# Zeroed bf16 products at the start in place of fp32 transposes, and the second bias's broadcast moved to another queue, in a fused ViT block

## The chip, the cores and the metric

The kernel runs on one core of a Trainium2 chip. The metric is the device time of one execution in microseconds (us), the median of several runs. All loads and stores of HBM are part of it.

## The reference

A block of a vision transformer for 32 images, cut to what matters here:

```
tokens = patches(x) @ W.T + b            # 32 images, 36 patches of 768 numbers, 256 out
h = concat(cls, tokens) + pos            # 32 x 37 tokens of 256
paths = sigmoid(h @ Wp + bp)             # 8 heads, depth 5
sim = cumprod(agree(paths_q, paths_k)).sum(-1) / 5
h = layernorm(h + (softmax(causal(sim)) @ (h @ Wv)) @ Wo)
y = silu((ln(h) * gamma + beta) @ dequant(fc1) + fc1_bias)
h = layernorm(h + 0.5 * (y @ dequant(fc2) + fc2_bias))
```

All of it is in fp32. The 1184 tokens stand one after the other; the last layernorm's result is the output.

## The kernel before, in words

Each engine has its own instruction list, written out by hand, and semaphores tie the lists together. TensorE (PE) runs nearly without a pause: patch products of one chunk of 8 images, then for each of eleven tiles of three images the projection, the scores, the weighing, and between them the feed-forward products of earlier tokens.

What matters here is the beginning. The patches are in four chunks. Chunk 0 comes with the token weights in the tile `first`, cut in four loads: half 0 of channel 0 (`first[:, 0, 0]`, 272 KB) and channel 1 (544 KB) on SyncE's queue (SP), half 1 of channel 0 (272 KB) and channel 2 (544 KB) on ScalarE's queue (ACT). This is so before and after the change. Chunks 1 to 3 (`xT`), the projection's weights (`wvp`), `wo`, and the feed-forward weights and scales (`q1`, `s1`, `q2`, `s2`) follow on SP's queue. Behind its part of `first`, ACT's queue has the columns of small vectors, three small loads of `bp`, and a broadcast of `fc2_bias` to 128 partitions (`b2`, 128 KB, L613).

PE begins with `keep_busy` (L375): twelve transposes of the identity into `bank_z`, whose results nobody reads. Then it turns a row of weights (L380, read by VectorE alone), and waits for `first_half_in[0]`, then `first_half_in[1]` in `first_products` (L387), then for channel 1 and for channel 2 in `more_products` (L393). Next come three products of chunk 1 (L405, `project`), and then `values_and_signs(0)` (L420 to L422), which waits for `wvp`. Each fp32 product of `first` shows as two records in the profile.

GpSimd (POOL) scales `b2` to `b2_quarter` (L354) behind the subset products of tile 1; `carry_over` (L339) adds it. `norm_powers(0)` and `carry_over(0)` are in the same loop at a = 1, `carry_over(1)` at a = 2.

Of the kernel before, what the change touches and what calls it, by code (L numbers as in the profile page):

```python
# [8 lines left out]
BF16 = mybir.dt.bfloat16  # L9
# [6 lines left out]
def vit_block(nc, first_in, patches_in, columns_in, wvp_in_rows, bp, wo_in_rows, fc1_q, fc1_scales, fc2_q, fc2_scales,  # L16
              fc2_bias, out):

    B, T, D = out.shape
    NP = T - 1  # L20
    LATER, C, _, KC, CP = patches_in.shape
    CHUNKS = LATER + 1
    KT = C * KC
# [17 lines left out]

    KEEP_BUSY = 12
    FIRST = NTOK % 128
    OUTS = 1 + NTOK // 128
    PAIR = 2 * 128
# [23 lines left out]
    def there(t):  # L71
        return 0 <= t < TILES

    def width(b):
        return 128 if b else FIRST
# [4 lines left out]
    def tokens_of(b):  # L80
        return slice(first_token(b), first_token(b) + width(b))
# [8 lines left out]
    with ExitStack() as ctx:  # L90
        def sb(name, shape, dt=F32):
            return ctx.enter_context(nc.sbuf_tensor(name, shape, dt))

        def ps(name, shape):
            return ctx.enter_context(nc.psum_tensor(name, shape, F32))

        def sem(name):
            return ctx.enter_context(nc.semaphore(name))
# [5 lines left out]
        bank_z = ps("bank_z", [128, 512])  # L104


        ident = sb("ident", [128, 128])
        allowed = sb("allowed", [128, IT, T])
        ones_keys = sb("ones_keys", [128, DH])
# [51 lines left out]
        b2 = sb("b2", [128, D])  # L161
# [14 lines left out]
        columns_in_sem, bias_in, b2_in = sem("columns_in_sem"), sem("bias_in"), sem("b2_in")  # L176
        wvp_in, wo_in = sem("wvp_in"), sem("wo_in")
        q1_in, q2_in, s1_in, s2_in = sem("q1_in"), sem("q2_in"), sem("s1_in"), sem("s2_in")
        ident_set, weight_set, consts, bias_step = sem("ident_set"), sem("weight_set"), sem("consts"), sem("bias_step")
        b2_ready = sem("b2_ready")  # L180
        weight_psum, weight_ready, posb_step, cls_ready = sem("weight_psum"), sem("weight_ready"), sem("posb_step"), sem("cls_ready")
        tok_psum, hT_ready = sem("tok_psum"), sem("hT_ready")
        dequant = sem("dequant")
# [46 lines left out]
        @block.sync  # L230
        def _(sp):
            def patch_block(chunk, c):
                sp.dma_start(xT[:, chunk - 1, c], patches_in[chunk - 1, c]).then_inc(x_in[chunk - 1][c], 16)

            sp.dma_start(first[:, 0, 0], first_in[0, :, 0]).then_inc(first_half_in[0], 16)
            sp.dma_start(first[:, 1], first_in[1]).then_inc(first_in_sem[0], 16)
            for c in range(C):
                patch_block(1, c)
            sp.dma_start(wvp[:], wvp_in_rows).then_inc(wvp_in, 16)
            for chunk in (2, 3):  # L240
                for c in range(C):
                    patch_block(chunk, c)
            sp.dma_start(wo[:], wo_in_rows).then_inc(wo_in, 16)
            sp.dma_start(q1[:], fc1_q).then_inc(q1_in, 16)
            sp.dma_start(s1[:].rearrange("p g n -> p (g n)"),
                         fc1_scales.rearrange("(o g) n -> o (g n)", o=1).broadcast_to([128, G1 * F])).then_inc(s1_in, 16)
            sp.dma_start(q2[:], fc2_q).then_inc(q2_in, 16)
            sp.dma_start(s2[:].rearrange("p g n -> p (g n)"),
                         fc2_scales.rearrange("(o g) n -> o (g n)", o=1).broadcast_to([128, G2 * D])).then_inc(s2_in, 16)
            for b in range(OUTS):  # L250
                sp.wait_ge(fin_ready, b + 1)
                sp.dma_start(out_flat[tokens_of(b), :], fin[b % 2][0:width(b), :]).then_inc(stored[b % 2], 16)
            sp.wait_ge(stored[0], 16 * ((OUTS + 1) // 2))
            sp.wait_ge(stored[1], 16 * (OUTS // 2))

        @block.gpsimd
        def _(pool):
# [54 lines left out]
            def subset_products(t):  # L312
                n = rows(t)
                pool.wait_ge(signs_ready, t + 1)
                pool.tensor_tensor(signs[0:n, :, 0], signs[0:n, :, 2], signs[0:n, :, 3], ALU.mult).then_inc(pairs_step, 1)  # L315
                s3 = signs[0:n, :, 4:5].broadcast_to([n, H, 2])
                pool.tensor_tensor(signs[0:n, :, 8:10], signs[0:n, :, 5:7], s3, ALU.mult).then_inc(pairs_step, 1)
                pool.wait_ge(pairs_step, 3 * t + 2)
                s5 = signs[0:n, :, 6:7].broadcast_to([n, H, 2])
                s4_s34 = signs[0:n, :, 5:11].rearrange("p h (a s) -> p h a s", s=3)[:, :, :, 0]  # L320
                pool.tensor_tensor(signs[0:n, :, 10:12], s4_s34, s5, ALU.mult).then_inc(pairs_step, 1)  # L321

            def norm_powers(b):
                w = width(b)
                pool.wait_ge(var3_ready, b + 1)
                pool.tensor_tensor(rstd3[0:w, :], var3[0:w, :], exponents[0:w, :], ALU.pow).then_inc(rstd3_ready, 1)  # L326

            def carry_over(b):
                w = width(b)
                pool.wait_ge(rstd3_ready, b + 1)  # L330
                pool.tensor_tensor(undo[0:w, :], rstd3[0:w, 0:1], rstd3[0:w, 2:3], ALU.mult).then_inc(carry_step, 1)
                pool.wait_ge(n2_ready, b + 1)
                pool.wait_ge(carry_step, 3 * b + 1)
                if b > 3:
                    pool.wait_ge(res_ready, b - 3)
                pool.tensor_scalar(carry[b % 4][0:w, :], n2[b % 2][0:w, :], undo[0:w, 0:1], 1.0, ALU.mult,
                                   ALU.mult).then_inc(carry_step, 1)
                pool.wait_ge(carry_step, 3 * b + 2)
                pool.tensor_tensor(carry[b % 4][0:w, :], carry[b % 4][0:w, :], b2_quarter[0:w, :], ALU.add).then_inc(carry_step, 1)  # L339

            def final_power(b):
                w = width(b)
                pool.wait_ge(fmv_ready, b + 1)
                pool.tensor_tensor(fvar[0:w], fmv[0:w, 1:2], quarter_eps[0:w], ALU.add).then_inc(fvar_ready, 1)  # L344
                pool.wait_ge(fvar_ready, b + 1)
                pool.tensor_tensor(frstd[0:w], fvar[0:w], half_power[0:w], ALU.pow).then_inc(frstd_ready, 1)  # L346

            subset_products(0)
            for a in range(LAST + 1):
                if there(a + 1):  # L350
                    subset_products(a + 1)
                if a == 0:
                    pool.wait_ge(b2_in, 16)
                    pool.tensor_scalar(b2_quarter[:], b2[:], 0.25, 1.0, ALU.mult, ALU.mult).then_inc(b2_ready, 1)  # L354
                    pool.wait_ge(b2_ready, 1)
                if a in SECOND_HALF_AT:
                    final_power(SECOND_HALF_AT[a])
                if a == FIRST_SUM_AT:
                    final_power(0)
                if a in BOTH_HALVES_AT:  # L360
                    final_power(BOTH_HALVES_AT[a])
                if a in OUT_AT:
                    norm_powers(OUT_AT[a])
                    carry_over(OUT_AT[a])
# [6 lines left out]
        def _(pe):  # L371
            mm = pe.matmul

            def keep_busy():
                for i in range(KEEP_BUSY):  # L375
                    pe.transpose(bank_z[:, (i % 4) * 128:(i % 4 + 1) * 128], ident[:], ident[:])  # L376

            def turn_weights_of_subsets():
                pe.wait_ge(weight_set, 5)
                pe.transpose(bank_w[:, 0:1], weight_row[:].rearrange("o i a b -> o (i a b)"),  # L380
                             ident[0:1, 0:1]).then_inc(weight_psum, 1)
# [143 lines left out]
            def feed_forward_out(b, q):  # L525
# [11 lines left out]
                    last = mm(z_bank(b)[0:w, 0:D], act2[:, f, in_pair(b)], w2[:, f, :], start=(f == 0), stop=(f == FB - 1))  # L537
                last.then_inc(z_psum, 1)

            pe.wait_ge(ident_set, 2)  # L540
            keep_busy()
            turn_weights_of_subsets()
            first_products()
            more_products(1)
# [61 lines left out]
        def _(act):  # L606
# [3 lines left out]
            act.wait_ge(bias_step, 1)  # L610
            for part in range(PARTS):
                act.dma_start(bias_f[32 * part:32 * part + 1], bp.rearrange("(o n) -> o n", o=1)).then_inc(bias_in, 16)
            act.dma_start(b2[:], fc2_bias.rearrange("(o n) -> o n", o=1).broadcast_to([128, D])).then_inc(b2_in, 16)  # L613
            act.preload_act_table(ACT.Exp)

            def signs_of(t):
# [80 lines left out]
        def _(dve):  # L697
# [99 lines left out]
            def second_weights(q):  # L797
# [3 lines left out]
                stt(out=w2[:, groups, :], in0=q2[:, groups, :], scalar=-ZERO_POINT, in1=s2[:, groups, :], op0=ALU.add,  # L801
                    op1=ALU.mult).then_inc(dequant, 1)

            dve.wait_ge(ident_set, 2)
            for i in range(4):
                some = slice(32 * i, 32 * (i + 1))
# [107 lines left out]
```

## Time and profile before

| | |
|---|---|
| median of 3 runs | 146.7 us (146.66 to 146.86) |
| the profiled execution's own time | 147.15 us |
| its span, first to last instruction | 145.4 us |
| PE busy | 139.2 us, 96% |
| mean granted TensorE clock over the span | 0.993 |
| HBM read, written | 9.26 MB, 1.21 MB |

The span leaves 1.75 us of the profiled execution outside it, at launch and end. The profiled execution is 0.45 us longer than the median of the unprofiled runs, so differences are worked out within the profile and then taken off the median.

### The profile page before, as it was taken

To read this page: it belongs to the slowest core of one execution; us is meant where nothing else is said; L and a number is where in the kernel's file an instruction comes from. 1 tells how busy PE (TensorE), PEld (TensorE's weight loads), DVE (VectorE), ACT (ScalarE), POOL (GpSimd) and SP (SyncE) were. 2 spreads that over 40 slices of the span, in tenths; PEclk is the share of its full clock that TensorE was granted. 3 is DMA by queue.
4 is the path that set the end of the run, shared out by engine and by line. 5 is a ranking of instruction groups with operands and counts; after the bars stand their busy time and mean duration, and the time that the engine had idled before them with its cause. 6 is when DMAs were issued, how large, how long until landed. Compare 5 with 4: busy or idle time off the path is not lost.

```text
span 145.4 us, 2692 instructions
## 1 busy us (share of the span) xinstructions
PE 139.2 (96%) x1028; PEld 110.2 (76%) x1028; DVE 72.9 (50%) x146; ACT 56.1 (39%) x124; POOL 48.0 (33%) x125
## 2 busy tenths in 40 slices
PE   6999999999999999999999999999999999999970
PEld 6777767756769776788787778878888878788850
DVE  2202244739879467771295976129684056420241
ACT  0300142324266483764764176475074512235000
POOL 6030121327063064750272175027342033620022
PEclk9999999999999999999999999999999999999997
DMA  4999999100000000001000100100010000110011
GB/s 162 390 240 410 431 430 424 65 0 5 0 2 0 0 9 0 14 0 36 0 0 5 36 0 5 36 0 0 0 41 21 15 0 0 41 36 0 0 38 36
DMA packets 4386, 10.64 MB, mean 73 GB/s; under 512 B 630, under 2 KB 1942, under 8 KB 3862
## 3 DMA queue, kind: packets, MB, share of 16 engines
q1 hardware_dynamic: 3792, 9.46, 17.0%
q10 hardware_dynamic: 582, 1.01, 2.4%
q8 instruction: 8, 0.13, 0.4%
q14 instruction: 4, 0.03, 0.1%
HBM read 9.26 MB, written 1.21 MB: 72 GB/s over the span
## 4 chain that ended last, share of the span: by engine, by line
PE 92%; DVE 4%; POOL 1%; issue 1%; POOLq 0%
PE bank_s L505 22%; PE bank_z L537 19%; PE bank_z L405 10%; PE bank_p L420 5%; PE bank_s L442 4%; PE bank_w L457 3%; PE bank_p L421 3%; PE bank_o L476 3%; PE bank_o L477 3%; PE bank_w L461 3%; PE bank_w L537 2%; PE bank_o L483 2%; PE bank_w L405 2%; PE bank_z L376 2%; PE bank_p L430 2%; DVE w L795 2%
## 5 line engine op out<-in xcount | busy, mean ns | idle before, releaser
L505 PE MATMUL bank_s<-hnT,w 128*128 128x256 f32 (+1 forms) x160 | 32.9, 364 | 0.0
L505 PEld LDWEIGHTS bank_s<-hnT,w 128*128 128x128 f32 x160 | 28.7, 190 | 3.8 <-ACT hnT L666 0.4
L537 PE MATMUL bank_z<-w,act 128*128 128x256 f32 x128 | 30.0, 381 | 0.0
L537 PEld LDWEIGHTS bank_z<-w,act 128*128 128x128 f32 x128 | 23.5, 190 | 3.0
L656 ACT ACTIVATE act<-bank_s,columns_sb 128x256 f32<-128x256 f32 (+1 forms) x40 | 16.1, 454 | 18.5 <-PE bank_s L505 18.5
L326 POOL TENSOR_TENSOR rstd<-var,exponents 128x3 f32<-128x3 f32 (+1 forms) x10 | 8.7, 871 | 36.6 <-DVE var L755 36.5
L742 DVE RECIPROCAL recip<-bank_w 128x222 f32<-128x222 f32 (+1 forms) x11 | 16.4, 1494 | 1.0 <-PE bank_w L461 1.0
L405 PE MATMUL bank_z<-xT,first 128*128 128x288 f32 x60 | 16.4, 415 | 0.0
L638 ACT ACTIVATE phi_q<-bank_p 128x222 f32<-128x222 f32 (+1 forms) x11 | 3.9, 351 | 27.4 <-PE bank_p L430 27.4
L749 DVE BATCH_NORM_STATS2 stats<-bank_o 128x6 f32<-128x256 f32 (+1 forms) x10 | 4.3, 430 | 17.8 <-PE bank_o L477 17.7
L405 PEld LDWEIGHTS bank_z<-xT,first 128*128 128x128 f32 x60 | 10.9, 190 | 3.0
L648 ACT ACTIVATE probs<-bank_s 111x888 f32<-111x888 f32 (+1 forms) x11 | 9.8, 888 | 6.7 <-PE bank_s L442 6.6
L737 DVE TENSOR_TENSOR probs<-probs,allowed 111x888 f32<-111x888 f32 (+1 forms) x11 | 11.5, 1047 | 1.4 <-ACT probs L648 1.4
L666 ACT ACTIVATE hnT<-bank_o,columns_sb 128x128 f32<-128x128 f32 (+1 forms) x20 | 7.9, 452 | 11.1 <-PE bank_o L483 11.1
L344 POOL TENSOR_TENSOR fvar<-fmv,quarter_eps 128x1 f32<-128x1 f32 (+1 forms) x10 | 1.9, 188 | 27.9 <-DVE fmv L783 27.9
L764 DVE TENSOR_SCALAR n<-bank_o,mv,rstd 128x256 f32<-128x256 f32 (+1 forms) x10 | 5.4, 542 | 8.6 <-POOL rstd L326 8.6
L315 POOL TENSOR_TENSOR signs<-signs 111x8 f32<-111x8 f32 (+1 forms) x11 | 4.3, 389 | 15.8 <-ACT signs L623 15.8
L775 DVE SCALAR_TENSOR_TENSOR res<-bank_z,carry 128x256 f32<-128x256 f32 x8 | 3.4, 422 | 12.1 <-PE bank_z L537 10.7
L321 POOL TENSOR_TENSOR signs<-signs 111x16 f32<-111x16 f32 (+1 forms) x11 | 8.0, 725 | 0.9
L420 PE MATMUL bank_p<-wvp,hT 128*111 128x296 f32 (+1 forms) x22 | 8.1, 452 | 0.0
L339 POOL TENSOR_TENSOR carry<-carry,b_quarter 128x256 f32<-128x256 f32 (+1 forms) x10 | 7.2, 724 | 0.8
L790 DVE TENSOR_SCALAR fin<-res,fmv,frstd 128x256 f32<-128x256 f32 (+1 forms) x10 | 4.1, 411 | 6.7 <-POOL frstd L346 6.6
(102 smaller groups left out, 192.8 us busy)
## 6 DMA issues: line engine op xcount, KB each, us to landing
xT<-in_patches SPq DMA_DIRECT2D x9, 288.0 KB, 9.2
q<-in_fc_q SPq DMA_DIRECT2D x2, 1024.0 KB, 13.7
s<-in_fc_scales SPq DMA_DIRECT2D x2, 1024.0 KB, 15.6
out<-fin SPq DMA_DIRECT2D x9, 128.0 KB, 1.7
first<-in_first SPq DMA_DIRECT2D x1, 544.0 KB, 4.5
first<-in_first ACTq DMA_DIRECT2D x1, 544.0 KB, 7.0
wvp<-in_wvp SPq DMA_DIRECT2D x1, 296.0 KB, 8.8
first<-in_first SPq DMA_DIRECT2D x1, 272.0 KB, 3.2
```

The source lines that it names most:

```text
L321: pool.tensor_tensor(signs[0:n, :, 10:12], s4_s34, s5, ALU.mult).then_inc(pairs_step, 1)
L326: pool.tensor_tensor(rstd3[0:w, :], var3[0:w, :], exponents[0:w, :], ALU.pow).then_inc(rstd3_ready, 1)
L339: pool.tensor_tensor(carry[b % 4][0:w, :], carry[b % 4][0:w, :], b2_quarter[0:w, :], ALU.add).then_inc(carry_step, 1)
L405: last = mm(token_bank(chunk, e)[:, 0:CP], weights_of(c, ih, e), patches_of(chunk, c, ih), start=(k == 0), stop=(k == KT - 1))
L420: mm(bank_p[0:n, 0:D + HD], hT[:, 0, columns(t)], wvp[:, 0, :], start=True, stop=False)
L505: last = mm(block[:, i], w1[:, e, f * 128:(f + 1) * 128], hnT[p % 2][:, e, 0:n], start=(e == 0), stop=(e == E2 - 1))
L537: last = mm(z_bank(b)[0:w, 0:D], act2[:, f, in_pair(b)], w2[:, f, :], start=(f == 0), stop=(f == FB - 1))
L648: act.activation(probs[0:n, :, :, 0:n], scores[:, :, :, 0:n], ACT.Exp, scale=1.0 / DEPTH).then_inc(exp_ready, 1)
L656: last = act.activation(act2[:, f, 0:pair_width(p)], hidden_block(p, j)[:, i], ACT.Silu, bias=b1_col[:, f:f + 1])
L666: last = act.activation(hnT[b // 2 % 2][:, e, in_pair(b)], bank_o[:, e * 128:e * 128 + w], ACT.Identity, scale=gamma_col[:, e:e + 1], bias ...
L737: tt(by_head, by_head, keep.broadcast_to([n, H, n]), ALU.mult).then_inc(probs_ready, 1)
L742: dve.reciprocal(recip[:, :, 0:n], by_group(bank_w[:, HG * R:2 * HG * R], n)).then_inc(recip_ready, 1)
```

## The change

Four edits:

- `keep_busy` issues ten bf16 products of a zeroed tile `warm` (128 x 256) in place of twelve fp32 transposes of the identity. It waits for `warm_set`, and not for the identity any more.
- VectorE (DVE) zeroes `warm` ahead of everything else.
- The broadcast of `fc2_bias` leaves ACT's queue and stands on SP's queue behind `wo`.
- POOL scales it one loop step later.

The four loads of `first` stay where they were.

```diff
-    KEEP_BUSY = 12
+    KEEP_BUSY = 10
+    WARM = 256
...
+        warm = sb("warm", [128, WARM], BF16)
...
             sp.dma_start(wo[:], wo_in_rows).then_inc(wo_in, 16)
+            sp.dma_start(b2[:], fc2_bias.rearrange("(o n) -> o n", o=1).broadcast_to([128, D])).then_inc(b2_in, 16)
             sp.dma_start(q1[:], fc1_q).then_inc(q1_in, 16)
...
-                if a == 0:
+                if a == 1:
                     pool.wait_ge(b2_in, 16)
...
             def keep_busy():
+                pe.wait_ge(warm_set, 1)
                 for i in range(KEEP_BUSY):
-                    pe.transpose(bank_z[:, (i % 4) * 128:(i % 4 + 1) * 128], ident[:], ident[:])
+                    mm(bank_z[:, (i % 2) * WARM:(i % 2 + 1) * WARM], warm[:, 0:128], warm[:], start=True, stop=True)
...
-            pe.wait_ge(ident_set, 2)
             keep_busy()
+            pe.wait_ge(ident_set, 2)
             turn_weights_of_subsets()
...
-            act.dma_start(b2[:], fc2_bias.rearrange("(o n) -> o n", o=1).broadcast_to([128, D])).then_inc(b2_in, 16)
...
+            dve.memset(warm[:], 0.0).then_inc(warm_set, 1)
             dve.wait_ge(ident_set, 2)
```

PE's list from its beginning, before:

```order
L376 MATMUL bank_z<-ident 128x128 x12
L380 MATMUL bank_w<-ident,weight_row 128x1
L387 MATMUL bank_p<-first 128x288
L387 MATMUL bank_o<-first 128x288
L387 MATMUL bank_p<-first 128x288
L387 MATMUL bank_o<-first 128x288
L393 MATMUL bank_p<-first 128x288 x2
```

The same place now (the lines of the code have moved by four):

```order
L380 MATMUL bank_z<-warm 128x256 x10
L384 MATMUL bank_w<-ident,weight_row 128x1
L391 MATMUL bank_p<-first 128x288
L391 MATMUL bank_o<-first 128x288
L391 MATMUL bank_p<-first 128x288
L391 MATMUL bank_o<-first 128x288
L397 MATMUL bank_p<-first 128x288 x2
```

Only the first row differs; what follows it has the same order.

SP's queue now, from the second load of `first` (`b` is the second bias, `q` and `s` are the feed-forward weights and scales):

```order
L238 DMA first<-in_first 128x1088
L235 DMA xT<-in_patches 128x576 x3
L241 DMA wvp<-in_wvp 128x592
L235 DMA xT<-in_patches 128x576 x6
L245 DMA wo<-in_wo 128x512
L246 DMA b<-in_fc_bias 128x256
L247 DMA q<-in_fc_q 128x2048
L248 DMA s<-in_fc_scales 128x2048
```

The row of `b` is new here; all rows above it are as before, and four loads stand behind it.

POOL's list now, from the subset products of tile 1 (`rstd` is `norm_powers`):

```order
L318 TENSOR_TENSOR signs<-signs 111x8
L320 TENSOR_TENSOR signs<-signs 111x8x2
L324 TENSOR_TENSOR signs<-signs 111x8x2
L318 TENSOR_TENSOR signs<-signs 111x8
L320 TENSOR_TENSOR signs<-signs 111x8x2
L324 TENSOR_TENSOR signs<-signs 111x8x2
L357 TENSOR_SCALAR b_quarter<-b 128x256
L329 TENSOR_TENSOR rstd<-var,exponents 32x3
L334 TENSOR_TENSOR undo<-rstd 32x1
```

Before, the row of `b_quarter` stood between the two groups of subset products; now it stands directly ahead of the first `rstd`.

## Rows read from the trace of the kernel before

**Rows 1.** The page: busy time of each engine, share of span and instructions; then slices
```profile
PE 139.2 (96%) x1028; PEld 110.2 (76%) x1028; DVE 72.9 (50%) x146; ACT 56.1 (39%) x124; POOL 48.0 (33%) x125
...
PEclk9999999999999999999999999999999999999997
```

**Rows 2.** The chain of work that ended last, shares by engine
```profile
PE 92%; DVE 4%; POOL 1%; issue 1%; POOLq 0%
```

**Rows 3.** The same chain, in order of time: start us, us, what
```profile
1.44 2.82 PE bank_z L376 x12
4.26 0.19 PE bank_w L380
4.46 1.26 PE bank_p L387 x2
5.71 0.96 PE bank_o L387 x2
6.67 0.62 PE bank_p L387 x2
7.29 0.48 PE bank_o L387 x2
7.78 0.97 PE bank_p L393 x4
...
9.72 0.97 PE bank_p L393 x4
...
11.66 1.46 PE bank_z L405 x6
...
14.11 0.02 PE bank_p L422
...
17.62 0.19 PE bank_p L430 x2
```

**Rows 4.** Timeline: start us, us, engine, line, op, tiles, shapes, count [idle before]
```profile
0.79 0.20 POOL L258 MEMSET ident<- 128x128 f32 x1 [0.29 <-POOLq L902]
...
1.42 1.06 DVE L807 COPY stacked<-ident 32x32 f32<-32x32 f32 x4 [1.42 <-POOL ident L265]
...
4.39 1.33 PE L387 MATMUL bank_p<-first 128*128 128x288 f32 x2
...
9.56 1.13 PE L393 MATMUL bank_p<-first 128*128 128x288 f32 x4
...
12.71 0.42 PEld L420 LDWEIGHTS bank_p<-wvp,hT 128*111 128x111 f32 x2
```

**Rows 5.** Timeline of the DMA issues of SP and ACT
```profile
0.79 0.38 SPq L235 DMA_DIRECT2D first<-in_first  x1
0.80 0.42 ACTq L607 DMA_DIRECT2D first<-in_first  x1
1.22 0.43 SPq L236 DMA_DIRECT2D first<-in_first  x1
...
1.72 0.45 ACTq L609 DMA_DIRECT2D first<-in_first  x1
...
3.23 0.47 SPq L239 DMA_DIRECT2D wvp<-in_wvp  x1
3.38 0.36 ACTq L613 DMA_DIRECT2D b<-in_fc_bias  x1
...
9.54 0.59 SPq L248 DMA_DIRECT2D s<-in_fc_scales  x1
```

**Rows 6.** DMA issues: count, KB each, median us from issue to landing
```profile
s<-in_fc_scales SPq DMA_DIRECT2D x2, 1024.0 KB, 15.6
...
first<-in_first SPq DMA_DIRECT2D x1, 544.0 KB, 4.5
first<-in_first ACTq DMA_DIRECT2D x1, 544.0 KB, 7.0
wvp<-in_wvp SPq DMA_DIRECT2D x1, 296.0 KB, 8.8
first<-in_first SPq DMA_DIRECT2D x1, 272.0 KB, 3.2
first<-in_first ACTq DMA_DIRECT2D x1, 272.0 KB, 3.4
...
b<-in_fc_bias ACTq DMA_DIRECT2D x1, 128.0 KB, 7.8
```

**Rows 7.** Stretches: busy us of each engine, PEclk, DMA share, GB/s
```profile
7.00:8.00 1.00, 1.00 (x6) 0.79 (x5) 0.00 (x0) 0.00 (x0) 0.00 (x0) 1.00 1.04 372
8.00:9.00 1.00, 1.00 (x6) 0.79 (x5) 0.00 (x0) 0.00 (x0) 0.00 (x0) 1.00 1.06 180
9.00:10.00 1.00, 1.00 (x5) 0.78 (x5) 0.00 (x0) 0.00 (x0) 0.71 (x4) 1.00 0.75 128
...
11.00:12.00 1.00, 1.00 (x6) 0.78 (x5) 0.49 (x2) 0.00 (x0) 0.00 (x0) 1.00 1.04 406
```

**Rows 8.** Timeline of POOL and DVE where the second bias and the first scales are used
```profile
22.05 0.41 POOL L354 TENSOR_SCALAR b_quarter<-b 128x256 f32<-128x256 f32 x1
...
28.01 0.22 POOL L321 TENSOR_TENSOR signs<-signs 111x16 f32<-111x16 f32 x1
31.65 0.87 POOL L326 TENSOR_TENSOR rstd<-var,exponents 32x3 f32<-32x3 f32 x1 [3.42 <-DVE var L755]
```

**Rows 9.** One line: the first scaling of the feed-forward weights
```profile
L795 DVE SCALAR_TENSOR_TENSOR w<-q,s x1: 2280/2280/2280, 37.5 to 37.5; 128x2048 f32<-128x2048 int32 x1
```

More of the change, by code:

```diff
@@ L179, in vit_block @@
         ident_set, weight_set, consts, bias_step = sem("ident_set"), sem("weight_set"), sem("consts"), sem("bias_step")
-        b2_ready = sem("b2_ready")
+        b2_ready, warm_set = sem("b2_ready"), sem("warm_set")
         weight_psum, weight_ready, posb_step, cls_ready = sem("weight_psum"), sem("weight_ready"), sem("posb_step"), sem("cls_ready")
@@ L538, in feed_forward_out @@
                 last.then_inc(z_psum, 1)
+            keep_busy()
             pe.wait_ge(ident_set, 2)
-            keep_busy()
             turn_weights_of_subsets()
```

## The prediction, made before the changed kernel ran

> **What bounds the kernel now.** I read the page first. PE is busy for 96% of the span [rows 1], and the chain of work that ended last runs on PE for 92% of it [rows 2]. So a microsecond taken from PE's list at its beginning moves everything behind it, unless a load is late. Then I read the chain in order of time [rows 3]. The first four pairs of records of L387 are the same work, yet they take 1.26, 0.96, 0.62 and 0.48 us, and from then on four records of the same size take 0.97 us. One record is thus 0.48 us at first and 0.242 us later: exactly a factor of two, the two levels 1.2 and 2.4 GHz of TensorE's clock. The view of the granted clock reads 9 tenths or 1.00 from the start [rows 1, 7]; the durations contradict it for this stretch, and I go by them. In the third pair, t at half speed and 0.62 - t at full must make one pair: t/0.96 + (0.62 - t)/0.48 = 1, so t = 0.28 and the clock rises at about 6.67 + 0.28 = 6.95 us on this time axis, whose pieces end about 0.15 us after the work streams; say 6.8. The twelve transposes from 1.44 us on were at half speed, and left the clock there.
>
> Next the loads. A load lands at its issue plus its time to landing [rows 5, 6]: half 0 of channel 0 at 0.79 + 3.2 = 4.0, half 1 at 0.80 + 3.4 = 4.2, channel 1 at 1.22 + 4.5 = 5.7, channel 2 at 1.72 + 7.0 = 8.7, wvp at 3.23 + 8.8 = 12.0, the second bias at 3.38 + 7.8 = 11.2. PE starts the first load's product at 4.39 [rows 4], 0.4 after the load is there, because transposes and L380 run until then. It starts channel 2 at 9.56 [rows 4], 0.85 after its landing, and loads the weights of L420 at 12.71 [rows 4], 0.7 after wvp. So PE bounds the beginning, but loads stand closely behind: a gain above about 0.7 us meets them.
>
> **The change, part by part.**
>
> The zeroed products. DVE is free until 1.42 [rows 4]. Zeroing takes about as long as POOL's memset of the same 128 x 128 words, 0.20 us from 0.79 [rows 4], so PE starts at about 1.03, not 1.44. For the length of one product there is a row of bf16 with 40 columns, 0.02 us at full speed (L422), and one of fp32 transposes, 0.19 us for two of 111 columns (L430) [rows 3]. By the first, 256 columns are 0.13 us at full and 0.26 at half speed; by the second, 0.22 and 0.44. Ten take 2.6 us at half speed by the first, 4.4 by the second, 1.3 at the least. I take the first, since it is bf16 too: they end by 3.6 at the latest. The Trainium skill ("TensorE: Matmul & The Clock Gate", Back-to-back issue gap) gives columns over 1.2 GHz for a slow product, 0.213 us here, by which the ten would end at about 3.2; either way it is ahead of the load.
>
> The start of the real work. PE now waits for the load at 4.0 instead of for its own transposes, and starts at about 4.07, taking the 0.04 us that it needed behind POOL's select for 1.40 to 1.44 [rows 4, 3]. That is 4.39 - 4.07 = 0.32 us earlier, for what it is worth at the clock it then has. L380's one column goes in the gap.
>
> The clock. If it is up by 4.07, the eight records of L387 take 8 x 0.242 = 1.94 us. They don't stream at once, since their first weights have to be loaded: before, the first pair's piece ends at 5.71, its two records streamed for 0.96 of that, and an end trails the streaming by 0.16 to 0.2 (L393's second half starts at 9.56 and its piece at 9.72 [rows 3, 4]), so they streamed from 4.55, 0.16 after the start at 4.39. Now it is 4.07 + 0.16 = 4.23 to 6.17. Channel 1 has landed at 5.7, so its eight records run to 8.11. Before, channel 2 started at 9.56; without a late load it could start 9.56 - 8.11 = 1.45 us earlier. This is the upper end. With channel 2 landing at 8.72 as before, it starts streaming at 8.72 + 0.04 + 0.16 = 8.92, and 0.64 us is left. This is the lower end, and wvp at 12.0 gives the same: 12.71 - 12.03 - 0.04 = 0.64.
>
> The second bias's broadcast. Between 8 and 10 us the DMA engines are busy (1.06 and 0.75) and move only 180 and 128 GB/s, where they move 372 before and 406 after [rows 7]. In just that time the broadcast is under way, behind channel 2 on its queue; it lands at 11.2. I read it as the cause: some 0.8 MB at the usual rate, 0.31 MB moved, so about 1.2 us of transfer time lost. Taken away, wvp and chunk 1 land up to 1.2 us earlier, and wvp no longer sets the lower end. Channel 2 lies ahead of the broadcast on its queue, and gains only what the neighbours' slow packets cost it from 7.5 us on; between nothing (8.72) and 8.0 I take 8.5. Then channel 2 streams from 8.70, and the gain is 9.56 - 8.70 = 0.86 us. The Trainium skill ("Trainium Kernel Development and Optimization", Key Constraints) says that all issuing queues share the same 16 DMA engines and interleave; by this alone the moved 128 KB would gain 0.3 us of landing for the rest, and the low rate in the rows says more.
>
> What costs nothing. DVE's memset lies in its wait for the identity until 1.42 [rows 4]. ACT loses an issue of 0.36 us [rows 5] and waits anyway. SP issues one more load, some 0.5 us, and q1, s1, q2, s2 land later by that and by the broadcast, at most 1.5 us; the last landed at about 9.54 + 17.4 = 27 (15.6 is the median of the two scales' loads [rows 5, 6]) and the first use is at 37.5 [rows 9], so 10 us of cover. POOL scales the bias for 0.41 us behind the row that ends at 28.23 and ahead of rstd at 31.65, which waits 3.42 us for DVE [rows 8]; the bias itself landed ahead of the weights. Without that cover the 0.41 us would go on the path of carry_over(0) only. Behind 11.7 us [rows 3] all engines follow PE and shift with it.
>
> Sum: 147.15 - 0.86 = 146.3 us for the profiled execution; on the median of the runs, 0.45 lower, 146.7 - 0.86 = 145.85.
>
> **The rivals.**
>
> B. The zeroed products don't bring the rise forward, and it comes at 6.8 again. For it: the transposes filled 2.8 us and did not. Then the records from 4.23 take 0.48 each, 5.35 of them until 6.8, the remaining 2.65 take 0.64: channel 1 starts at 7.45 instead of 7.62. The gain is 0.16 us, 146.55. A rise between 4.1 and 6.8 lies between this and the forecast. Against it: the Trainium skill (the same TensorE page, Part 4: PE-mode transpose) says that transposes don't count as PE-busy the same way. The rows agree so far as twelve of them left the clock low, and the rise came only behind real products; by that rule ten real products can bring it ahead of the load, which is my forecast.
>
> C. Slower: the gap. Transposes kept PE at work from 1.44 without a break to the first load; the new products end at 3.2 to 3.6 and PE is idle until 4.07, 0.5 to 0.9 us. If the rise before was owed to unbroken work since 1.44, that work now begins at 4.07, 2.63 later, and a rise that is late by as much comes at 9.43. Then 10.8 records of 0.48 run until 9.43 and 13.2 of 0.242 behind it, to 12.62 instead of 11.66 - 0.16 = 11.50 [rows 3]: 1.1 us lost, 147.8. Each microsecond of a later rise costs 0.5; above 6.8 + 0.9 = 7.7 us this shows as slower. For it: nothing in the trace tells transposes' share in the rise.
>
> D. The products are longer than I think, 0.44 us each [rows 3], and end at 1.03 + 4.4 = 5.4, above the load's 4.0. With the clock up, channel 1 then starts at 5.4 + 0.16 + 1.94 = 7.5, a gain of 0.1; with it still low until 6.8 they lose 0.4 to 0.5. From 146.6 to 147.2.
>
> **How the numbers follow.** The forecast (clock up before or soon after the first load, gain 0.64 to 1.45, 145.25 to 146.05) has 0.52; B 0.24, of which 0.06 is a rise early enough to be measured; C 0.16; D 0.08, of which 0.02 faster, 0.03 the same and 0.03 slower. A measurement tells about 0.2%, 0.3 us, from no change. Faster: 0.52 + 0.06 + 0.02 = 0.60. The same: 0.18 + 0.03 = 0.21. Slower: 0.16 + 0.03 = 0.19. The predicted time is 145.85, the likeliest case's. The range 145.3 to 147.0 takes in nearly all of it, B, most of D and a rise that is only a little late; C at its full price, 147.8, is left out.
>
> **What would show it.** PE's first product at about 1.0, ten of about 0.21 to 0.26 us, end by 3.6; L391's first record at 4.07, its records 0.242 apart from the first, or 0.48 for some; L397's second half (channel 2) preceded by an idle time that a load ended, if the clock was early; no dip in GB/s at 8 to 10 us, but a smaller one behind wo at some 16 us; channel 2 landing before 8.7; b_quarter at about 27.5 and no idle time added at L339. The prediction is wrong if the records of L391 stay at 0.48 beyond 5.5 us, or if the landing of channel 2 moves back.

## The result: slower by 0.6 to 1.1%, and the profile after

The changed kernel took 148.41 us in the median of four executions (147.97 to 149.02), the kernel before 146.78 on the same chip: a ratio of 1.0109 with a 95% interval of 1.0066 to 1.0152. A second timing on a chip of its own, with 12 executions of the changed kernel and 23 of the kernel before, gave 147.93 against 147.08 us, 1.0057 (1.0034 to 1.0080). The change makes the kernel slower; how much is less sure, since executions of the changed kernel lie up to 1.9 us apart (147.09 to 148.95 in the second timing, against 146.42 to 147.56 for the kernel before). Both medians lie above the forecast of 145.85 us and above its range, 145.3 to 147.0.

The profiled execution took 147.97 us, the shortest of the four and 0.82 more than that of before. The page shows nothing wrong at first sight, PE as busy as ever beside [rows 1]; but the chain of work has a new part, a wait for a load, beside [rows 2]:

```profile
span 146.0 us, 2690 instructions
...
PE 139.6 (96%) x1026; PEld 109.6 (75%) x1026; DVE 73.1 (50%) x147; ACT 56.1 (38%) x124; POOL 48.1 (33%) x125
...
PE 90%; DVE 4%; DMA 2%; POOL 1%; issue 1%; POOLq 0%
```

The chain in order of time (start us, us, what), to be read beside [rows 3]:

```profile
0.79 3.30 DMA first<-in_first
4.09 0.04 issue
4.13 1.33 PE bank_p L391 x2
5.46 0.96 PE bank_o L391 x2
6.42 0.96 PE bank_p L391 x2
7.38 0.96 PE bank_o L391 x2
8.34 1.03 PE bank_p L397 x4
9.37 0.97 PE bank_o L397 x4
...
12.28 1.46 PE bank_z L409 x6
```

All eight records of `first_products` now take 0.48 us, and the clock rises only within the first record of L397, at about 8.3 us. Before, it rose at 6.8. The start of the real work is 0.26 us earlier (4.13 for 4.39), and yet L409 comes at 12.28 in place of 11.66, 0.62 later. That is the whole difference of the two spans (146.0 and 145.4); nothing behind it adds to it. The sum closes: the rise is 1.5 us later, and 1.5 us at half speed lose 0.75; the earlier start, at half speed, gives back 0.13.

The new work on PE and its surroundings (timeline: start us, us, engine, line, tiles, shapes [idle before, what ended it]):

```profile
0.89 0.17 DVE L807 MEMSET warm<- 128x128 uint32 x1 [0.89 <-PEq L906]
...
1.11 2.31 PE L380 MATMUL bank_z<-warm 128*128 128x256 bf16 x10 [1.11 <-DVE warm L807]
...
3.35 0.26 PE L384 MATMUL bank_w<-ident,weight_row 1*128 1x1 f32 x1
...
4.13 1.33 PE L391 MATMUL bank_p<-first 128*128 128x288 f32 x2 [0.52 <-DMA first<-in_first]
```

The products last until 3.42, L384 until 3.62, and then PE is idle for 0.52 us until the first load is there. Beside it in [rows 3, 4] the transposes and L380 lead into L387 with no idle time.

The second bias behaves as said. Stretches with PEclk, DMA share and GB/s last, beside [rows 7]; the dip has moved from 8 to 10 us to 15 to 16:

```profile
8.00:9.00 1.00, 1.00 (x5) 0.70 (x4) 0.00 (x0) 0.00 (x0) 0.00 (x0) 1.00 1.03 389
9.00:10.00 1.00, 1.00 (x6) 0.79 (x5) 0.00 (x0) 0.00 (x0) 0.71 (x4) 1.00 1.00 393
...
15.00:16.00 1.00, 1.00 (x6) 0.79 (x5) 0.00 (x0) 0.41 (x2) 0.59 (x3) 1.00 0.88 166
```

And its scaling on POOL, beside [rows 8]:

```profile
28.82 0.41 POOL L357 TENSOR_SCALAR b_quarter<-b 128x256 f32<-128x256 f32 x1
32.34 0.87 POOL L329 TENSOR_TENSOR rstd<-var,exponents 32x3 f32<-32x3 f32 x1 [3.11 <-DVE var L758]
```

It lies within POOL's wait for DVE, 3.11 us of which are left.

### The profile page after: what moved, and what is told of

Its sections match the earlier page's. It is cut to its first block, busy times and chain, and to the rows that moved or that the text cites. A ratio compares the mean times of both kernels' runs of the same rounds, so it can differ in the third digit from the quotient of the medians.

```text
span 146.0 us, 2690 instructions
## 1 busy us (share of the span) xinstructions
PE 139.6 (96%) x1026; PEld 109.6 (75%) x1026; DVE 73.1 (50%) x147; ACT 56.1 (38%) x124; POOL 48.1 (33%) x125
## 4 chain that ended last, share of the span: by engine, by line
PE 90%; DVE 4%; DMA 2%; POOL 1%; issue 1%; POOLq 0%
PE bank_s L509 22%; PE bank_z L541 19%; PE bank_z L409 10%; PE bank_p L424 5%; PE bank_s L446 4%; PE bank_w L461 3%; PE bank_p L425 3%; PE bank_o L480 3%; PE bank_o L481 3%; PE bank_w L465 3%; PE bank_w L541 2%; DMA first<-in_first 2%; PE bank_o L487 2%; PE bank_w L409 2%; PE bank_p L434 2%; PE bank_p L391 2%
## 5 line engine op out<-in xcount | busy, mean ns | idle before, releaser
L409 PE MATMUL bank_z<-xT,first 128*128 128x288 f32 x60 | 16.4, 415 | 0.0
L409 PEld LDWEIGHTS bank_z<-xT,first 128*128 128x128 f32 x60 | 10.9, 190 | 3.0
```

Source lines behind the costliest of these rows:

```text
L409: last = mm(token_bank(chunk, e)[:, 0:CP], weights_of(c, ih, e), patches_of(chunk, c, ih), start=(k == 0), stop=(k == KT - 1))
```

## The experiments

Two theories stood. **Gap**: the idle time between the warm-up and the first load's product puts off the clock's rise (rival C). **Kind**: zeroed bf16 products do less for the clock than fp32 transposes of the identity. The moved bias was a third suspect. Each kernel was timed against the kernel before on the same chip; the ratios are those on record, and differ from the quotient of the two medians by up to 0.06%. One execution of each kernel was profiled; the moment at which the clock rose in it is worked out from the lengths of its pairs of records as in the prediction, and stands in the table at the end of this part.

**Fourteen products: the gap closed.**

```diff
-    KEEP_BUSY = 10
+    KEEP_BUSY = 14
```

> The changed kernel with 14 zeroed products in place of 10, so that they run from 1.1 to about 4.3 us and no idle time is left ahead of the first load's product (landing at 4.09). Gap theory (the 0.9 us of idle time between the warm-up and the first load put off the clock's rise): the rise comes back to 6.8 us or earlier, and the time to 146.0 to 146.8 us. Kind theory (zeroed bf16 products raise the clock less than the fp32 transposes did, or not at all): the rise stays where it was, 8.3 to 10 us, and the time at 148.0 to 149.0, some 0.1 later for the start.

Measured: 146.93 us against 146.89, ratio 0.9999 (0.9985 to 1.0014), a little above the 146.8 that I had expected at most. Four more useless products take the loss away. Its timeline on PE:

```profile
1.11 3.17 PE L380 MATMUL bank_z<-warm 128*128 128x256 bf16 x14 [1.11 <-DVE warm L807]
4.21 0.26 PE L384 MATMUL bank_w<-ident,weight_row 1*128 1x1 f32 x1
4.40 1.33 PE L391 MATMUL bank_p<-first 128*128 128x288 f32 x2
5.52 1.07 PE L391 MATMUL bank_o<-first 128*128 128x288 f32 x2
6.43 0.65 PE L391 MATMUL bank_p<-first 128*128 128x288 f32 x2
```

No idle time stands in these rows, and the third pair is at full speed already (0.65 for 1.17 at half speed). Kind has fallen as the cause of the loss: products of zeroes, without the idle time, do no worse than transposes.

**No warm-up at all**, the kernel before without its transposes:

```diff
             pe.wait_ge(ident_set, 2)
-            keep_busy()
             turn_weights_of_subsets()
```

> The kernel before with its twelve transposes left out; PE's first work is L380 and then the first load's product at about 4.1 us. If the transposes count nothing towards the rise: the same rise as before and a start 0.3 us earlier, 146.5 to 146.8 us. If they count (both the gap theory and the kind theory say so): the rise comes at 8 us or later and the time is 148 to 149 us, like the changed kernel's.

Measured: 148.13 us against 146.89, 1.0090 (1.0063 to 1.0116). So the transposes do count. They had left the clock low while they ran, but without them the rise comes later, at 7.7 us in the profiled execution in place of 6.8:

```profile
7.30 0.85 PE L387 MATMUL bank_o<-first 128*128 128x288 f32 x2
7.99 1.13 PE L393 MATMUL bank_p<-first 128*128 128x288 f32 x4
```

The changed kernel, with ten products, is about as slow as one with no warm-up.

**Eight transposes**: the old kind of work, with a gap.

```diff
-    KEEP_BUSY = 12
+    KEEP_BUSY = 8
```

> The kernel before with 8 transposes in place of 12: they end at about 3.3 us and leave the same idle time ahead of the first load as the changed kernel's products. Gap theory: as slow as the changed kernel, 147.8 to 148.8 us. Kind theory: transposes count for themselves and a gap of 0.8 us matters little, 146.5 to 147.2 us.

Measured: 147.88 us against 146.89, 1.0066 (1.0041 to 1.0092). This gives the kernel before the loss of the changed kernel without any of its edits:

```profile
1.45 1.97 PE L376 MATMUL bank_z<-ident 128*128 128x128 f32 x8 [1.45 <-POOL ident L265]
3.35 0.26 PE L380 MATMUL bank_w<-ident,weight_row 1*128 1x1 f32 x1
4.04 1.33 PE L387 MATMUL bank_p<-first 128*128 128x288 f32 x2 [0.43 <-DMA first<-in_first]
...
6.12 1.09 PE L387 MATMUL bank_p<-first 128*128 128x288 f32 x2
7.05 0.65 PE L387 MATMUL bank_o<-first 128*128 128x288 f32 x2
```

The profiled execution is the fastest of its nine, 147.09 us. Its clock rose at 7.0, only 0.2 later than in the profile of before, and its span is the same 145.4 us. It shows the idle time; the later rise that the slower executions must have had stands in no trace of this kernel.

**The bias's move alone**:

```diff
+            sp.dma_start(b2[:], fc2_bias.rearrange("(o n) -> o n", o=1).broadcast_to([128, D])).then_inc(b2_in, 16)
             sp.dma_start(q1[:], fc1_q).then_inc(q1_in, 16)
...
-            act.dma_start(b2[:], fc2_bias.rearrange("(o n) -> o n", o=1).broadcast_to([128, D])).then_inc(b2_in, 16)
...
-                if a == 0:
+                if a == 1:
                     pool.wait_ge(b2_in, 16)
```

> The kernel before with the second bias's broadcast alone moved to SP's queue behind wo, and its scaling one step later. My working said that it gains only where a load is waited for; with the rise at 6.8 none is, so 146.6 to 146.9 us, no change, and no dip in GB/s at 8 to 10 us. The rival, that the moved load itself costs time (later landing of the weights, the shared queue), gives 147 us or more, up to the whole 1.6 us of the changed kernel.

Measured: 147.11 us against 146.89, 1.0014 (0.9999 to 1.0029): no gain, perhaps a small loss, and not the cause. The dip is at 15 to 16 us here too.

```profile
8.00:9.00 1.00, 1.00 (x6) 0.76 (x5) 0.00 (x0) 0.00 (x0) 0.10 (x1) 1.00 1.03 395
...
15.00:16.00 1.00, 1.00 (x6) 0.79 (x5) 0.60 (x2) 0.00 (x0) 0.00 (x0) 1.00 0.71 188
```

**Ten products, but late.** Up to here the gap could still stand for "too little work". This kernel has exactly the ten products of the changed one, moved up to the load:

```diff
             def keep_busy():
                 pe.wait_ge(warm_set, 1)
+                pe.wait_ge(weight_set, 5)
```

> The changed kernel, whose ten zeroed products also wait for GpSimd's row of weights, so that they start at about 2.0 us instead of 1.1 and end at about 4.2, right ahead of the first load's product. The number of products is as in the changed kernel; only the idle time is moved from behind them to ahead of them. Gap theory: the rise comes like that of the kernel before or a little later, since the unbroken work starts at 2.0 instead of 1.4: 146.8 to 147.5 us. Amount theory (ten are too few, wherever they stand, 2.1 us of work against 2.8): as the changed kernel, 148.0 to 148.6 us.

Measured: 147.17 us against 146.96, 1.0018 (0.9998 to 1.0039). The same ten products, and 0.8 to 1.2 us less than the changed kernel's medians, which were measured on other chips; by the ratios, 1.0018 stands against 1.0057 and 1.0109. The clock rose at 6.4:

```profile
2.12 2.29 PE L381 MATMUL bank_z<-warm 128*128 128x256 bf16 x10 [2.12 <-POOL weight_row L278]
4.34 0.26 PE L385 MATMUL bank_w<-ident,weight_row 1*128 1x1 f32 x1
4.54 1.33 PE L392 MATMUL bank_p<-first 128*128 128x288 f32 x2
5.66 1.00 PE L392 MATMUL bank_o<-first 128*128 128x288 f32 x2
6.50 0.65 PE L392 MATMUL bank_p<-first 128*128 128x288 f32 x2
```

It is where the idle time stands that counts. Amount has fallen as the main cause; the 0.2 us that are left, not clear of noise, could be due to the later start.

**Twelve products: most of the gap closed.**

```diff
-    KEEP_BUSY = 10
+    KEEP_BUSY = 12
```

> The changed kernel with 12 zeroed products in place of 10; they end at about 3.9 us, so some 0.4 us of idle time is left in place of 0.9 (L384 lies in it). Gap theory, if any idle time counts: near the changed kernel, 147.8 to 148.4 us. If only a long one does: like 14 products, 146.9 us. In between the time says how the cost grows with the gap.

Measured: 146.95 us against 146.96, 0.9996 (0.9974 to 1.0019). In its profile L384 runs from 3.78 to 4.04 and the load's product starts at 4.10, so hardly any idle time is left, and not the 0.4 us (with L384 in it) that I had expected; how the cost grows with the idle time it therefore doesn't tell:

```profile
1.11 2.74 PE L380 MATMUL bank_z<-warm 128*128 128x256 bf16 x12 [1.11 <-DVE warm L807]
3.78 0.26 PE L384 MATMUL bank_w<-ident,weight_row 1*128 1x1 f32 x1
4.10 1.33 PE L391 MATMUL bank_p<-first 128*128 128x288 f32 x2
```

One of its 12 executions took 148.26 us all the same; what it owed that to, its times don't tell.

**Fourteen products, the bias left where it was**, and the same with channel 2 in two loads. First the base:

```diff
-    KEEP_BUSY = 10
+    KEEP_BUSY = 14
...
-            sp.dma_start(b2[:], fc2_bias.rearrange("(o n) -> o n", o=1).broadcast_to([128, D])).then_inc(b2_in, 16)
...
+            act.dma_start(b2[:], fc2_bias.rearrange("(o n) -> o n", o=1).broadcast_to([128, D])).then_inc(b2_in, 16)
```

> The kernel before with 14 zeroed products from 1.1 us in place of the transposes, and the second bias left on ACT's queue: the half of the change that is about TensorE, without its gap. Gap theory, with 0.33 us of earlier start of the unbroken work worth half of that: 146.6 to 146.8 us, and 0.2 under e1 if the move of the bias costs what e4 hints at. Kind theory has fallen already; it would say 148.

Measured: 146.68 us against 146.96, 0.9976 (0.9963 to 0.9989). It beats the kernel before by 0.24%, and the changed one. This is the comparison of like with like, with the bias in one place and no idle time in either: the products do a little better than the transposes. They are of another kind and also begin 0.33 us earlier, and no run parts the two. Its profiled execution is one in which the clock rose early, by about 4.5 us, and its first rows look like what I had forecast for the changed kernel:

```profile
4.40 0.75 PE L390 MATMUL bank_p<-first 128*128 128x288 f32 x2
4.99 0.65 PE L390 MATMUL bank_o<-first 128*128 128x288 f32 x2
5.47 0.65 PE L390 MATMUL bank_p<-first 128*128 128x288 f32 x2
5.96 0.65 PE L390 MATMUL bank_o<-first 128*128 128x288 f32 x2
...
8.73 1.24 PE L396 MATMUL bank_p<-first 128*128 128x288 f32 x4 [0.18 <-DMA first<-in_first]
```

`first_products` is at full speed from its second record or earlier, and then PE waits for channel 2 of the first chunk. The weight loads of the same stretch show the next load behind it, `wvp`, which lands at 3.22 + 9.0 = 12.2 us:

```profile
8.73 0.78 PEld L396 LDWEIGHTS bank_p<-first 128*128 128x128 f32 x4 [0.64 <-DMA first<-in_first]
...
12.35 0.27 PEld L423 LDWEIGHTS bank_p<-wvp,hT 128*111 128x111 f32 x2 [0.42 <-issue]
```

The profile names nothing that released L423. Its other operand, `hT`, was ready at 11.43, so `wvp` is the likely one; that is argued from its landing, not shown. So even without the idle time the gain is 0.24%, some 0.35 us, and not 0.86.

Then channel 2 in two halves:

```diff
+            sp.dma_start(first[:, 2, 1], first_in[2, :, 1]).then_inc(first_in_sem[1], 16)
...
-            act.dma_start(first[:, 2], first_in[2]).then_inc(first_in_sem[1], 16)
+            act.dma_start(first[:, 2, 0], first_in[2, :, 0]).then_inc(first_in_sem[1], 16)
...
-                pe.wait_ge(first_in_sem[c - 1], 16)
+                pe.wait_ge(first_in_sem[c - 1], 16 * c)
```

> As e8_fourteen_b2_back, and channel 2 of chunk 0 in two loads, half of it on SP's queue ahead of chunk 1 and half on ACT's. Channel 2 should land at about 7.5 us in place of 8.7 to 8.9, so an early rise of the clock is no longer held up by it. Theory that the load holds the fastest executions: 0.1 to 0.3 us under e8, the fastest executions more so (below 146.3). Rival, that the clock's rise is the only bound: the same as e8.

Measured: 146.80 us against 146.96, 0.9993 (0.9980 to 1.0006): no gain over the base, where I had expected 0.1 to 0.3 us. The wait for channel 2 is gone from its profile, also one with an early clock, and L397's second half starts at 8.64. But the first weights of `wvp`, which this edit puts one load further back (landing at 3.63 + 8.3 = 11.9), are loaded only at 12.17, hardly before the base's 12.35:

```profile
8.64 1.13 PE L397 MATMUL bank_p<-first 128*128 128x288 f32 x4
...
12.20 0.47 PE L424 MATMUL bank_p<-wvp,hT 128*111 128x296 f32 x1
```

**Ten products, the bias left where it was**: the base above with the gap put back.

```diff
-    KEEP_BUSY = 14
+    KEEP_BUSY = 10
```

> The kernel with ten zeroed products from 1.1 us and the bias left on ACT's queue: e8_fourteen_b2_back with four products fewer, hence with the idle time of 0.9 us ahead of the first load. If the gap is the whole cause, as slow as the changed kernel, 147.8 to 148.6 us. If the moved bias carries a share beyond e4's 0.15 us, nearer to 147.3.

Measured: 147.67 us against 147.08, 1.0046 (1.0023 to 1.0068); a little below what I expected. Its profiled execution, 147.24 us, is one of its faster ones, with the rise at 7.3:

```profile
7.15 0.72 PE L390 MATMUL bank_o<-first 128*128 128x288 f32 x2
7.70 1.13 PE L396 MATMUL bank_p<-first 128*128 128x288 f32 x4
```

The changed kernel was timed beside it:

> The changed kernel as it is, on the chip of this call and with more executions than the four of its first timing. Expected 148.2 us, 0.7 to 1.1% above the kernel before, with executions spread over 1 us or more.

Measured: 147.93 us against 147.08, 1.0057 (1.0034 to 1.0080), below the 0.7% that I had expected at least. Its profiled execution took 148.09 us, and its clock rose at 9.0, later than in the first profile of this kernel:

```profile
7.15 1.17 PE L391 MATMUL bank_o<-first 128*128 128x288 f32 x2
8.11 1.57 PE L397 MATMUL bank_p<-first 128*128 128x288 f32 x4
9.52 1.13 PE L397 MATMUL bank_o<-first 128*128 128x288 f32 x4
```

The four missing products thus make 0.9976 into 1.0046, with nothing else changed (on two chips), and the moved bias adds 0.11% in this pair, within the noise.

All kernels, by the idle time ahead of the first load's product (PE's, with L380's single column not counted as idle). Rise and span are those of the one profiled execution:

```
warm-up                from-to us  idle us  bias on  rise us  span us  ratio to before
14 products            1.11-4.28   none     ACT      4.5      144.9    0.9976
14, channel 2 in two   1.11-4.28   none     ACT      4.9      144.7    0.9993
14 products            1.11-4.28   none     SP       6.4      145.2    0.9999
12 transposes          1.45-4.27   none     SP       6.2      145.1    1.0014
12 transposes          1.44-4.26   none     ACT      6.8      145.4    1 (before)
10 products late       2.12-4.41   none     SP       6.4      145.2    1.0018
12 products            1.11-3.85   0.06     SP       6.9      145.3    0.9996
8 transposes           1.45-3.42   0.43     ACT      7.0      145.4    1.0066
10 products            1.11-3.43   0.49     ACT      7.3      145.5    1.0046
10 products (changed)  1.11-3.43   0.49     SP       9.0      146.3    1.0057
10 products (changed)  1.11-3.42   0.52     SP       8.3      146.0    1.0109
none                   -           1.90     ACT      7.7      145.8    1.0090
```

Each row has one trace, and executions of one kernel differ, so a single rise says little. Together they say more: all five with 0.4 us or more of idle time rose at 7.0 or later, all seven with less at 6.9 or earlier, and from a rise at 6.2 on the span grows with it, within 0.1 us, from 145.1 to 146.3 us.

## Why the prediction was wrong

**What bounds the kernel**: right. The loss of the first 12 us is the loss of the span.

**The length and start of the products**: right within the bounds. PE starts them at 1.11 (I said 1.03), one each 0.21 us, and they end at 3.42 (3.6 at the latest). The Trainium skill's figure ("TensorE: Matmul & The Clock Gate", Back-to-back issue gap), columns over 1.2 GHz, 0.213 us here, agrees with the trace: four more products took 0.86 us longer (3.17 for 2.31), 0.215 each. My 0.26 from the row of 40 columns was too long. The load's product started at 4.13 (4.07). D has fallen with it.

**The clock**: this is the step that failed, "if it is up by 4.07", and with it the 0.86 us. It was not up by then: it rose at 8.3 and 9.0 us in the two profiled executions of the changed kernel, later than the 6.8 of before. Nor would it have been without the idle time: the profiles of kernels without it have the rise between about 4.5 and 6.9. I gave this case 0.52, on the reading that the transposes had done nothing and real products would. The run without a warm-up shows that the transposes did count: leaving them out costs 0.90%. That the clock stayed low while they ran was no sign against them. I had cited the Trainium skill (same page, Part 4: PE-mode transpose), by which transposes don't count as PE-busy the same way; here the twelve transposes are worth 0.90%, and 8 transposes and 10 products lose nearly the same. So for these fp32 transposes the measurement decides against counting them as nothing. That they count a little less than products isn't excluded: with the bias in one place 14 products are 0.24% faster than 12 transposes, and begin earlier.

**Rival C** is what happened, and I gave it 0.16. Its mechanism is shown three ways: closing the gap takes the loss away (14 and 12 products), moving the same ten products up to the load takes most of it away, and cutting a gap into the old warm-up makes it. Its price, 1.1 us for a rise at 9.43, lies between the two timings' 1.6 and 0.85; the profiled executions had the rise at 8.3 and 9.0, and lost 0.6 and 0.9 of span. Its rule for how late the rise comes, as much later as the unbroken work begins (2.63 us), isn't borne out: in the profiled executions with ten early products it came 0.5 to 2.2 us later than before, and without any warm-up 0.9. By what rule idle time puts off the rise stays open. I had worked out the idle time, 0.5 to 0.9 us, and the trace gave 0.52 (0.7 with L384 in it). The lengths that made it: a product takes as long as a transpose did (2.31 us for ten, 2.82 for twelve), there are two fewer, and they begin 0.33 us earlier, so the warm-up's end moved from 4.26 [rows 3] to 3.42. The old one reached the load and a little beyond. In the forecast itself I counted the delay of the first load's product as a cost alone, and it was also the cover.

**The range** up to 147.0 left the full price of C, 147.8, out, by the small chance that I gave it; the kernel took 148.41 and 147.93.

**The second bias**: half right. The dip in GB/s belongs to it, and moved with it. The rest of the loads gained: wvp took 7.9 us to land in place of 8.8 [rows 6]. But channel 2 landed later, not earlier: 7.2 us behind its issue in place of 7.0, at 8.9 and not at the 8.5 that I took:

```profile
first<-in_first ACTq DMA_DIRECT2D x1, 544.0 KB, 7.2
wvp<-in_wvp SPq DMA_DIRECT2D x1, 296.0 KB, 7.9
```

Among the other profiled kernels it took 6.8 to 7.3 with the bias moved and 7.0 to 7.2 with it in place, so the move does nothing for channel 2 that can be seen. Between kernels that differ in the bias alone, its move cost 0.11% (ten products), 0.14% (the kernel before) and 0.23% (14 products, timed on two chips), each within or at the edge of the intervals; that the sign is the same three times hints at a small cost, which isn't shown, and whose place no run shows. Why the move gains nothing with a slow clock: behind the first, no load is waited for.

**What costs nothing**: right. DVE's memset lay in its wait, POOL's 0.41 us too, the weights were in time (first use at 38.2 us), and PE waits for no load behind 4.13 us.

## What to carry to other kernels

Work that is there only to raise TensorE's clock has to last until the first real product can start. Here 12 products, with 0.06 us of idle time left, cost nothing that can be seen, nor did 14, which held up that product by some 0.3 us; ten, with 0.5 us idle, cost 0.5 to 1.1%. What lies between 0.06 and 0.4 us wasn't tried. When such filler is replaced by another kind or moved to an earlier start, set its end against the landing of the load again. And that the clock was still low during a warm-up says nothing against the warm-up: only a run without it does.

## What the runs showed of the hardware

- Zeroed bf16 products, whose results nobody reads, served the clock at least as well as fp32 transposes of the identity did (0.9976 with 14 of them, no idle time and the bias in place; 0.9999 with the bias moved).
- About 0.5 us of idle time between such work and the first real product costs nearly as much as no such work at all (1.0046 to 1.0109 against 1.0090).
- The moment of the rise differs between executions of one kernel: in the profiled ones with an unbroken warm-up it came between the first and the third pair of L387 or its counterpart. The spans of the twelve executions with ten products and the bias in place lie between 145.4 and 146.6 us, those with 14 products between 144.7 and 145.3, where an early rise meets the wait for channel 2. With the spans growing with the rise in the table, this is the likely source of the wide intervals.
- The view of the granted clock reads 1.00 for the first microseconds in all these traces, while the durations of one and the same product there are twice those of later.
- A broadcast of one row of 1 KB to 128 partitions, 128 KB in all, takes the rate of all queues from about 390 to between 128 and 188 GB/s for one to two microseconds, wherever it stands.
